# Turning the own query product round, and moving eight negations from ScalarE to VectorE, in an eight-core audio tower

## The chip, the cores and the metric

One Trainium2 chip, eight cores. Every core runs the same program on data of its own; nothing is exchanged between them. The time is the device time of the slowest core in microseconds (us), taken as the median of several executions.

## The reference

The input is a batch of eight sequences, each of 375 frames of 23 numbers. Three layers follow each other:

```
h = batch_norm(relu(windows(x) @ W.T + b))            # 8 x 371 x 128, statistics over the whole batch
h = h + nystrom(layer_norm(layer_norm(h)), x2 = x + attention)
h = h + ffn(layer_norm(h))

# Nystrom attention, 8 heads of 64, 64 landmarks (means over six positions)
attn1 = softmax(q @ k_l.T)     attn2 = softmax(q_l @ k_l.T)     attn3 = softmax(q_l @ k.T)
out   = attn1 @ pinv(attn2) @ (attn3 @ v) + conv33(v)
# pinv: z = x.T / (max column sum * max row sum over the batch), then six times
z = 0.25 z (13 I - xz (15 I - xz (7 I - xz)))

# feed-forward: 128 positions, each with a 128x128 matrix of its own
w   = softmax(scales / (|x_t - pos_n| + 0.1))
out = sum_n w[t, n] * (x_t @ value_weight[n]) @ out_W.T + out_b
```

## The kernel before, in words

Each core computes the first layer for the whole batch, because its normalisation needs all of it, and the softmax of the landmarks (`attn2`) for the whole batch, because the first guess of the pseudo-inverse needs a maximum over it. From there on a core works on its own sequence alone, in three tiles of 126 tokens.

The order of the work on each engine is written out by hand: there is one instruction list per engine (TensorE `pe`, ScalarE `act`, VectorE `dve`, GpSimd `pool`, SyncE `sp`), and semaphores join them. An engine works through its list strictly in order; a wait holds up all that stands behind it on that engine.

**The keys of the own landmarks, `b_own`.** Queries and keys are never formed. `g_q` holds for each head the product of the query and key weights (128 x 128), `landmarks[:, 0, :]` the own 64 landmarks with the channels on the partitions. `b_own` (128 channels x 8 heads x 64 landmarks) is needed by `keys_scores` (line 458), which makes the scores of `attn3`. `own_keys` (434) makes it with one product per head, `g_q` as the stationary weights and 64 landmark columns passing through: four heads right after `landmark_keys(1, p)` (399), ahead of `landmark_scores(2, 0)` and `(3, 1)` (406); the other four after the product that transposes `x` (454, signal `xt_mm`). ScalarE then copies `bank[4]` to `b_own` (881).

**The pseudo-inverse.** `iteration(k)` for k = 1 to 5 runs on 64 x 64 matrices, four pairs of heads at a time. TensorE multiplies (`heads_product`, 454), ScalarE copies the square to `pS2` (`squared`, 911) and the product to `pY` (`stepped`, 927), VectorE makes `pSq` (1390), `pD` (1394), the next `pS` (1410) and `pP` (`new_p`, 1379 and 1382). Between these, the lists hold the other work on the own sequence: `fill` on TensorE (`query_scores`, `e3_transposed` 511, `project` 506, the product `ut` 606, `a1_transposed` 517, `values_projected` 565); the softmax pieces `exponentials1`, `e3_kept`, `a1_kept` on ScalarE; `maxima1`, `less_maxima1`, `sums1` (1362, 1364) and, in round 5, `uw` (1434) on VectorE.

**The norms of the own tiles.** For each of the three tiles of `attn1`, ScalarE takes exponentials (`exponentials1(i)`, 894), VectorE sums them and inverts the sums (`sums1(i)`), GpSimd multiplies (1137), and TensorE transposes the result (`a1_transposed(i)`).

**The low part of the feed-forward weights.** The last stage multiplies in a rounded type, so the weights are held twice: `v_hi` (rounded as loaded) and `v_lo`, the rest. `v_lo` is made in 32 chunks of 128 x 512: first `-v_hi` is written by an engine (`negated`, 858 on ScalarE, 1277 on VectorE), then a DMA from GpSimd's queue adds the original weights to it (`low_added`, 1117), four chunks at a time. `by_dve(c)` says whose chunk it is, and `low_room` (264) holds the waits for the room, since `v_lo` and `v_hi` lie over data of the earlier stages. GpSimd's list has the loads 0 to 4, then the three multiplications of line 1137, then the loads 5 to 7 (chunks 20 to 31). Load k waits until all chunks up to its last have been negated.

**The last stage.** `products(i)` (699 to 701): three products per chunk; VectorE (1537) and ScalarE with GpSimd (1052, 1157) weigh and add them. In tile 0, chunk c waits for load c // 4. This stage begins when the attention is through, at about 83 us.

Of the kernel before, what the change touches and what calls it, by code (L numbers as in the profile page):

```python
# [18 lines left out]
ACT = mybir.ActivationFunctionType  # L19
# [57 lines left out]
def audio_tower(nc, win_in, pack_a_in, pack_b_in, pack_c_in, pack_d_in, wqkt_in, rows_in, vw, out):  # L77
    with ExitStack() as ctx:
        def sb(name, shape, dt=F32, at=ctx):
            return at.enter_context(nc.sbuf_tensor(name, shape, dt))  # L80
# [69 lines left out]
        pY = [sb(f"pY{i}", [P, PAIRS, M], at=early) for i in range(2)]  # L150
        pD = [sb(f"pD{i}", [P, PAIRS, M], at=early) for i in range(2)]
        pS2, pSq, pP, pZ = (sb(n, [P, PAIRS, M], at=early) for n in ("pS2", "pSq", "pP", "pZ"))
        early.close()
        acc = sb("acc", [P, 2, SUMS * GRP, P])
        gw = acc[:, 0, 0:PAIRS, :]
# [45 lines left out]
        def half(k):  # L201
            return slice(64 * (k % 2), 64 * (k % 2) + 64)
# [4 lines left out]
        def cols(i, w=P):  # L207
            return slice(i * w, (i + 1) * w)
# [50 lines left out]


        def by_dve(c):
            return 4 <= c < 14

        def low_room(eng, c):

            eng.wait_ge(s[f"ld_v{c // CPL}"], 16)
            eng.wait_ge(s["h_sum"], 1)
            eng.wait_ge(s["z_mm"], 2)
            if c * CHUNK + CHUNK > FREE_1:
                eng.wait_ge(s["sim2_mm"], TWOS)  # L270
                eng.wait_ge(s["b_mm"], 2)
                eng.wait_ge(s["a_kept"], 1)
            if c * CHUNK + CHUNK > FREE_2:
                eng.wait_ge(s["cs_mm"], TWOS)
# [24 lines left out]
        def _(pe):  # L299
# [131 lines left out]
            landmark_scores(1, 3)  # L431
            for p in range(1, PAIRS):
                landmark_keys(1, p)
            def own_keys(hds):
                for hd in hds:
                    mm = pe.matmul(bank[4][:, cols(hd, M)], g_q[:, hd % 2 * PAIRS + hd // 2, :], landmarks[:, 0, :],
                                   start=True, stop=True)
                mm.then_inc(s["b_mm"], 1)

            pe.wait_ge(s["a_evac_a"], 3)  # L440
            own_keys(range(4))
            pe.wait_ge(s["a_evac_a"], 4)
            pe.wait_ge(s["a_evac_v"], 4)
            pe.wait_ge(s["h_sum"], 1)
# [20 lines left out]

            pe.wait_ge(s["x_done"], 1)
            heads_product(bank[5], x, lambda r, p: ident[r, r], "xt_mm")
            own_keys(range(4, HEADS))
            pe.wait_ge(s["sub2"], 1)
            pe.wait_ge(s["xt_evac"], 1)  # L470
            heads_product(bank[2], xt, lambda r, p: xt[r, p, :], "xx_mm")
# [8 lines left out]

            column_sums(0)
            column_sums(1)
            pe.wait_ge(s["b_evac"], 1)
            keys_scores(0, 5)
            pe.wait_ge(s["x1_evac"], 1)
            pe.wait_ge(s["sub2"], 2)
# [268 lines left out]
        def _(act):  # L755
# [91 lines left out]
            def exponentials2_summed(q, k):  # L847
                act.wait_ge(s["mx2"], q + 1)
                for hd in range(HEADS):
                    at = HEADS * q + hd  # L850
                    ins = act.activation(e2[:, q, hd, :], bank[k][:, cols(hd, M)], ACT.Exp,
                                         bias=msim[:, at:at + 1], accum_out=sums[:, at:at + 1])
                ins.then_inc(s["e2_v"], 1)

            def negated(first, last):
                for c in range(first, last):
                    low_room(act, c)
                    act.activation(v_lo[:, cols(c, GRP), :], v_hi[:, cols(c, GRP), :].bitcast(F32), ACT.Copy, scale=-1.0)\  # L858
                        .then_inc(s["v_neg_a"], 1)
# [14 lines left out]
            exponentials2(0)  # L874
            keep_landmark_keys(1, 2)
            exponentials2_summed(1, 3)
            act.wait_ge(s["xt_mm"], 1)
            act.activation(xt[:], by_block(bank[5][:, 0:PM]), ACT.Copy).then_inc(s["xt_evac"], 1)
            exponentials2(2)
# [12 lines left out]
            def exponentials1(i):  # L892
                act.wait_ge(s["e1_sub"], i + 1)
                act.activation(e1[R, i], e1[R, i], ACT.Exp).then_inc(s["e1_exp"], 1)
# [34 lines left out]
            for k in range(1, ITERS):  # L929
                if k == RESYNC:  # L930
                    act.wait_ge(s["z2_mm"], 1)
                    act.activation(pZ[:], by_block(bank[1][:, 0:PM]), ACT.Copy).then_inc(s["z2_evac"], 1)
                    stepped(k - 1)
                    exponentials1(1)
                    negated(24, 26)
                squared(k)
                if k == 1:
                    act.wait_ge(s["poly_step"], 2)
                    act.wait_ge(s["x_done"], 1)
                    act.activation(pY[0][:], x[:], ACT.Copy, scale=cmx[:, 3:4]).then_inc(s["y0_done"], 1)  # L940
                    convolved(2, 5)
                    exponentials3(1)
                    negated(19, 20)
                if k == 2:
                    exponentials3(2)
                    convolved(3, 6)
                if k == 3:
                    negated(22, 24)
                if k not in (RESYNC, ITERS - 1):
                    stepped(k - 1)  # L950
                if k == 1:
                    negated(20, 21)
                if k == 2:
                    exponentials3(3)
                    negated(21, 22)
                if k == 3:
                    exponentials1(0)
                    e3_kept(0)
                    e3_kept(1)
                if k == 4:  # L960
                    e3_kept(2)
                    e3_kept(3)
                    exponentials1(2)
                    negated(26, 28)
                    act.wait_ge(s["ut_mm"], 1)
                    act.activation(ut[:], by_block(bank[6][:, 0:PM]), ACT.Copy).then_inc(s["ut_evac"], 1)
                if k == 5:
                    negated(28, 30)
                    stepped(k - 1)
                    a1_kept(0)  # L970
                    negated(30, 32)
# [188 lines left out]
        def _(dve):  # L1160
# [223 lines left out]
            for k in range(1, ITERS):  # L1384
                S, D = pS[k % 2], pD[k % 2]
                if k == RESYNC:
                    dve.wait_ge(s["sy_mm"], 1)
                    dve.tensor_copy(S[:], by_block(bank[1][:, 0:PM])).then_inc(s["s_done"], 1)
                dve.wait_ge(s["s_done"], k)
                dve.scalar_tensor_tensor(pSq[:], S[:], cmx[:, 5:6] if k == 1 else 7 / 4, eye(0), ALU.mult, ALU.add)\  # L1390
                    .then_inc(s["sq_done"], 1)
                dve.wait_ge(s["sq_done"], k)
                dve.wait_ge(s["s2_evac"], k + 1)
                dve.scalar_tensor_tensor(D[:], pS2[:], -1 / 4, pSq[:], ALU.mult, ALU.add)\
                    .then_inc(s["d_done"], 1)
                if k == 1:
                    dve.scalar_tensor_tensor(pP[:], pP[:], quarter, eye(1), ALU.mult, ALU.add).then_inc(s["p_done"], 1)
                    maxima3(1)
                    dve.wait_ge(s["p_done"], 1)
                elif k != RESYNC:  # L1400
                    new_p(k - 1)
                if k == 3:
                    less_maxima1(0)
                    maxima1(1)
                if k == 4:
                    sums1(0)
                if k < ITERS - 1 and k != RESYNC - 1:
                    n = k + 1 if k < RESYNC else k
                    dve.wait_ge(s["sn_mm"], n - 1)
                    dve.scalar_tensor_tensor(pS[(k + 1) % 2][:], S[:], cmx[:, 6:7] if k == 1 else 13 / 4,  # L1410
                                             by_block(bank[1][:, 0:PM]), ALU.mult, ALU.add)\
                        .then_inc(s["s_done"], 1)
                if k == 1:
                    maxima3(2)
                    maxima3(3)
                if k == 2:
                    maxima1(0)
                if k == 4:
                    sums1(1)
                if k in (RESYNC - 1, ITERS - 1):  # L1420
                    if k == ITERS - 1:
                        dve.wait_ge(s["e3_exp"], PAIRS)
                        dve.reciprocal(rr3[:], s3[:]).then_inc(s["rr3_done"], 1)
                    new_p(k)
                if k == 3:
                    less_maxima1(1)
                    maxima1(2)
                    less_maxima1(2)
                if k == 4:
                    sums1(2)  # L1430
                if k == 5:
                    dve.wait_ge(s["uw_mm"], 2)
                    dve.wait_ge(s["rr3_done"], 1)
                    dve.tensor_tensor(uw[:], bank[6][:].rearrange("p (a c) -> p a c", c=P),
                                      rr3[:, :, None].to_broadcast([P, PAIRS, P]), ALU.mult).then_inc(s["uw_evac"], 1)
# [188 lines left out]
```

## Time and profile before

| | |
|---|---|
| median of three runs | 159.81 us (159.5 to 174.6) |
| the profiled execution's own time | 159.16 us |
| its span, slowest core | 157.3 us (cores 156.8 to 157.3) |
| granted TensorE clock, all cores | 1.000 |
| busy share of the span | PE 95%, DVE 79%, ACT 75%, POOL 48% |
| instructions on the two sides of TensorE | PE 1268, PEld 1268 |
| chain that ended last, share of the span | PE 63%, DVE 11%, ACT 10%, POOL 5%, DMA 5%, issue 4% |

Engines: PE is TensorE's multiplying, PEld its weight loading, DVE VectorE, ACT ScalarE, POOL GpSimd. The span runs from the first to the last instruction of the program; the execution's own time is 1.86 us more. In a timeline row stand the start, the time from there to the end, the engine and line, the operation with its output and inputs, the shape, the count, and in brackets the idle time of the engine just before and what ended it. "issue" there means that the profile shows nothing that the engine waited for.

### The profile page before, as it was taken

How to read it: one execution, taken by the hardware profiler on the slowest of the kernel's cores; microseconds unless marked ns; L12 is line 12 of the kernel's file. 1: busy time of each engine (PE TensorE's matmuls, PEld its weight loads, DVE VectorE, ACT ScalarE, POOL GpSimd, SP SyncE). 2: the span in 40 equal slices, each digit the busy share in tenths (PEclk: the TensorE clock that was granted, in tenths of full speed). 3: DMA queues.
4: the chain of work that ended last, by engine and by line, in shares of the span. 5: the costliest groups of instructions: out<-in, count | busy, mean ns of one | idle time of the engine just before them, and what ended most of it. 6: DMA issues, size and time to landing. Idle time of an engine off the chain costs nothing.

```text
span 157.3 us, 3772 instructions; the slowest of 8 cores (156.8 to 157.3 us)
## 1 busy us (share of the span) xinstructions
PE 149.5 (95%) x1268; PEld 113.1 (72%) x1268; DVE 123.8 (79%) x409; ACT 118.4 (75%) x362; POOL 75.6 (48%) x87
## 2 busy tenths in 40 slices
PE   7998998999999999978999999999999999999993
PEld 3346965758666677867887788887777877777882
DVE  0068997798988954858437899998999887999891
ACT  3266977678697877674679999888888878887870
POOL 4007810046020010028300049999699985989870
DMA  5999999999999999900799920000000000000000
GB/s 113 192 313 300 285 298 323 331 342 335 304 210 221 210 219 210 206 15 2 117 210 208 221 52 2 0 2 6 0 0 0 0 16 0 2 4 2 0 16 16
DMA packets 4238, 20.87 MB, mean 133 GB/s; under 512 B 469, under 2 KB 1576, under 8 KB 2040
## 3 DMA queue, kind: packets, MB, share of 16 engines
q0 software_dynamic: 2304, 16.78, 43.3%
q1 hardware_dynamic: 1765, 3.75, 9.2%
q8 instruction: 10, 0.16, 0.4%
q10 hardware_dynamic: 150, 0.10, 0.2%
q14 instruction: 9, 0.07, 0.2%
HBM read 20.44 MB, written 0.19 MB: 131 GB/s over the span
## 4 chain that ended last, share of the span: by engine, by line
PE 63%; DVE 11%; ACT 10%; POOL 5%; DMA 5%; issue 4%; SPq 1%; DVEq 0%; POOLq 0%
PE bank L699 10%; PE bank L701 10%; PE bank L700 10%; PE bank L454 8%; POOL acc L1157 5%; PE bank L399 5%; DMA win<-win_in 5%; PE bank L463 2%; PE bank L311 2%; PE bank L506 2%; ACT d L784 2%; PE bank L390 2%; PE bank L645 1%; PE bank L458 1%; DVE big_a L1203 1%
## 5 line engine op out<-in xcount | busy, mean ns | idle before, releaser
L1157 POOL TENSOR_TENSOR acc<-acc,zring 126x512 f32<-126x512 f32 x41 | 53.9, 1331 | 20.0 <-ACT zring L1052 17.7
L1052 ACT ACTIVATE zring<-bank,fa 126x128 f32<-126x128 f32 x168 | 47.5, 395 | 8.5 <-PE bank L701 8.4
L1537 DVE SCALAR_TENSOR_TENSOR acc<-bank,fa,acc 126x128 f32<-126x128 f32 x182 | 49.2, 341 | 2.8 <-PE bank L701 2.7
L699 PE MATMUL bank<-v_hi,xhi 128*126 128x512 f32 x95 | 38.2, 402 | 0.2 <-DVE acc L1534 0.2
L701 PE MATMUL bank<-v_hi,xlo 128*126 128x512 f32 x95 | 37.6, 396 | 0.0
L700 PE MATMUL bank<-v_lo,xhi 128*126 128x512 f32 x95 | 37.4, 394 | 0.0
L699 PEld LDWEIGHTS bank<-v_hi,xhi 128*126 128x126 f32 x95 | 17.7, 187 | 4.9 <-issue 0.9
L701 PEld LDWEIGHTS bank<-v_hi,xlo 128*126 128x126 f32 x95 | 17.7, 186 | 4.3
L700 PEld LDWEIGHTS bank<-v_lo,xhi 128*126 128x126 f32 x95 | 17.7, 187 | 4.0
L1117 POOL DMA_DIRECT2D v_lo<-vw x8 | 7.1, 1048 | 19.1 <-ACT v_lo L858 19.1
L858 ACT ACTIVATE v_lo<-v_hi 128x512 fp32r<-128x512 f32 x22 | 12.8, 623 | 0.0
L1166 DVE BATCH_NORM_STATS2 bnst<-ht 128x6 f32<-128x371 f32 x8 | 4.4, 548 | 8.1 <-ACT ht L764 7.9
L1137 POOL TENSOR_TENSOR e<-e,s 126x512 f32<-126x512 f32 x3 | 3.3, 1102 | 14.6 <-DVE s L1364 14.6
L1100 POOL DMA_DIRECT2D v_hi<-vw x8 | 4.6, 591 | 10.5 <-DMA pack_b<-pack_b_in 10.5
L764 ACT ACTIVATE ht<-bank,pack_a 128x371 f32<-128x371 f32 x8 | 4.6, 571 | 5.1 <-PE bank L311 5.0
L399 PE MATMUL bank<-landmarks,g_k 128*128 128x256 f32 x32 | 8.1, 392 | 0.0
L399 PEld LDWEIGHTS bank<-landmarks,g_k 128*128 128x128 f32 x32 | 5.7, 189 | 1.8 <-issue 1.2
L340 PE MATMUL bank<-pack_b,ht 128*126 128x128 f32 x48 | 6.1, 279 | 0.7 <-DVE ht L1176 0.7
L1127 POOL COPY a_own<-big_a 128x512 f32<-128x512 f32 x1 | 0.6, 632 | 12.0 <-DVE big_a L1248 12.0
L340 PEld LDWEIGHTS bank<-pack_b,ht 128*126 128x126 f32 x48 | 5.7, 189 | 0.9 <-issue 0.8
L303 PE MATMUL bank<-zring 128*128 128x512 f32 x6 | 5.3, 1052 | 1.0 <-DVE zring L1161 1.0
L1052 ACT ACTIVATE acc<-bank,fa 126x128 f32<-126x128 f32 x20 | 5.6, 368 | 0.8 <-PE bank L701 0.6
(232 smaller groups left out, 270.0 us busy)
## 6 DMA issues: line engine op xcount, KB each, us to landing
v_hi<-vw POOLq DMA_DIRECT2D x8, 1024.0 KB, 17.8
v_lo<-vw POOLq DMA_DIRECT2D x8, 1024.0 KB, 15.2
pack_c<-pack_c_in SPq DMA_DIRECT2D x1, 1152.0 KB, 11.2
win<-win_in SPq DMA_DIRECT2D x3, 324.6 KB, 7.3
wqkt<-wqkt_in SPq DMA_DIRECT2D x1, 512.0 KB, 8.8
win<-win_in SPq DMA_DIRECT2D x2, 162.3 KB, 3.9
rows<-rows_in SPq DMA_DIRECT2D x1, 192.0 KB, 11.2
pack_b<-pack_b_in SPq DMA_DIRECT2D x1, 190.5 KB, 8.2
```

The costliest lines, as they stand in the source:

```text
L303: pe.matmul(bank[7][:], zring[:, 0, 0:P], zring[:, 0, None, 0:P].to_broadcast([P, 4, P]), start=True, stop=True)
L340: mm = pe.matmul(bank[DBANK[b]][R, cols(i)], ht[:, b, tile(i)], centre, start=True, stop=True)
L399: mm = pe.matmul(bank[4 + p][:, cols(q, 256)], g_k[:, q * PAIRS + p, :], landmarks[:, 4 * n:4 * n + 4, :], start=True, stop=True)
L454: mm = pe.matmul(to[r, cols(p, M)], left[r, p, :], right(r, p), start=True, stop=True)
L699: pe.matmul(to[R, :], xhi[:, i, :], v_hi[:, cols(c, GRP), :], start=True, stop=False)
L700: pe.matmul(to[R, :], xhi[:, i, :], v_lo[:, cols(c, GRP), :], start=False, stop=False)
L701: pe.matmul(to[R, :], xlo[:, i, :], v_hi[:, cols(c, GRP), :], start=False, stop=True)\
L858: act.activation(v_lo[:, cols(c, GRP), :], v_hi[:, cols(c, GRP), :].bitcast(F32), ACT.Copy, scale=-1.0)\
L1052: ins = act.activation(to, product_bank(i, c)[R, cols(j)], ACT.Copy, scale=fa[R, i, GRP * c + j:GRP * c + j + 1])
L1117: pool.dma_start(v_lo[:, cols(k, n), :], vw[:, cols(k, n), :], accum_op=ALU.add).then_inc(s[f"ld_v{k}"], 16)
L1157: pool.tensor_tensor(to, to, zring[R, n % ZR, :], ALU.add).then_inc(s["accp"], 1)
L1537: dve.scalar_tensor_tensor(to, prod, w, to, ALU.mult, ALU.add).then_inc(s["acc_step"], 1)
```

## The change

1. `b_own` is made the other way round. Two products with the 64 own landmarks as weights and four heads' `g_q` (512 columns) passing through fill the two halves of `bank[4]`, where the first `own_keys` stood. ScalarE copies the bank to `b_tok`, scratch room in the first two blocks of `e3`, ahead of `xt`; after the product that transposes `x`, four transposes bring `b_tok` back into `bank[4]`, where the second `own_keys` stood. `low_room` waits for the two products alone.
2. Chunks 20 to 27 are negated by VectorE: 20 and 21 in round 3, ahead of `less_maxima1(1)`; 22 at the end of round 4; 23 to 27 in round 5, ahead of the last `new_p`. ScalarE drops them, and negates 28 and 29 in round 4 rather than 5.
3. The norms come earlier: `exponentials1(2)` right after `exponentials1(1)`; `sums1(0)` ahead of `pD` of round 4, `sums1(1)` ahead of the next `pS`, `sums1(2)` alone left behind it.

```
-            return 4 <= c < 14
+            return 4 <= c < 14 or 20 <= c < 28
...
-                eng.wait_ge(s["b_mm"], 2)
+                eng.wait_ge(s["b_mm"], 1)
...
-            own_keys(range(4))
+            for q in range(2):
+                mm = pe.matmul(bank[4][half(q), :], landmarks[:, 0, :], g_q[:, q * PAIRS:(q + 1) * PAIRS, :],
+                               start=True, stop=True)
+            mm.then_inc(s["b_mm"], 1)
...
-            own_keys(range(4, HEADS))
+            pe.wait_ge(s["b_evac"], 1)
+            for p in range(PAIRS):
+                t = pe.transpose(bank[4][:, cols(p)], b_tok[:, cols(p)], ident)
+            t.then_inc(s["b_mm"], 1)
...
-            pe.wait_ge(s["b_evac"], 1)
+            pe.wait_ge(s["b_evac"], 2)
             keys_scores(0, 5)
...
             exponentials2_summed(1, 3)
+            act.wait_ge(s["b_mm"], 1)
+            act.activation(b_tok, bank[4][:], ACT.Copy).then_inc(s["b_evac"], 1)
             act.wait_ge(s["xt_mm"], 1)
...
                     exponentials1(1)
-                    negated(24, 26)
+                    exponentials1(2)
...
-                if k == 3:
-                    negated(22, 24)
...
-                if k == 1:
-                    negated(20, 21)
...
-                    negated(21, 22)
...
-                    exponentials1(2)
-                    negated(26, 28)
+                    negated(28, 30)
...
-                    negated(28, 30)
                     stepped(k - 1)
...
                 dve.wait_ge(s["sq_done"], k)
+                if k == 4:
+                    sums1(0)
                 dve.wait_ge(s["s2_evac"], k + 1)
...
                 if k == 4:
-                    sums1(0)
+                    sums1(1)
...
+                if k == 3:
+                    negated(20, 22)
                 if k == 2:
                     maxima1(0)
-                if k == 4:
-                    sums1(1)
...
                         dve.reciprocal(rr3[:], s3[:]).then_inc(s["rr3_done"], 1)
+                        negated(23, 28)
                     new_p(k)
...
                 if k == 4:
                     sums1(2)
+                    negated(22, 23)
```

## Rows read from the trace of the kernel before

**Rows 1.** The chain that ended last, 38 to 46 us: start, time, what.
```profile
39.10 0.75 DVE v_lo L1277 x2
...
45.86 0.65 PE bank L477 x32
```

**Rows 2.** Timeline of PE, 29 to 43 us.
```profile
29.09 0.55 PE L366 MATMUL bank<-pack_b,big_a 128*128 128x128 f32 x3
...
38.29 1.00 PE L436 MATMUL bank<-landmarks,g_q 128*128 128x64 f32 x8
39.29 1.94 PE L406 MATMUL bank<-big_a,landmarks 128*64 128x512 f32 x8
...
41.77 1.10 PE L436 MATMUL bank<-landmarks,g_q 128*128 128x64 f32 x8
```

**Rows 3.** Timeline of ACT, 41 to 45 us.
```profile
41.88 0.38 ACT L878 ACTIVATE xt<-bank 128x256 f32<-128x256 f32 x1 [1.29 <-PE bank L454]
...
42.91 0.60 ACT L881 ACTIVATE b_own<-bank 128x512 f32<-128x512 f32 x1
43.82 0.63 ACT L845 ACTIVATE e<-e 128x512 f32<-128x512 f32 x1 [0.32 <-DVE e L1258]
```

**Rows 4.** Timeline of PE at 68 us: core 6, the slowest.
```profile
68.00 0.49 PE L511 MATMUL bank<-pack_b,e 128*126 128x128 f32 x3 [1.06 <-issue]
68.32 1.04 PE L506 MATMUL bank<-pack_c,rest 128*126 128x128 f32 x8
69.30 0.68 PE L454 MATMUL bank<-pD,pS 64*64 64x64 f32 x16
```

**Rows 5.** The same place on core 5.
```profile
67.35 0.49 PE L511 MATMUL bank<-pack_b,e 128*126 128x128 f32 x3 [0.79 <-issue]
```

**Rows 6.** DMA queues from 57.5 to 65.7 us: packets, MB, share of 16 engines.
```profile
q0 software_dynamic: 235, 1.76, 103.5%
```

**Rows 7.** The same from 65.7 to 66.9 us.
```profile
q8 instruction: 1, 0.02, 4.9%
```

**Rows 8.** Timeline of DVE, 63 to 77 us.
```profile
63.04 0.42 DVE L1382 TENSOR_TENSOR pP<-bank,eyes 128x256 f32<-128x256 f32 x1 [1.11 <-PE bank L454]
...
67.83 0.43 DVE L1394 SCALAR_TENSOR_TENSOR pD<-pS,pSq 128x256 f32<-128x256 f32 x1 [1.49 <-ACT pS L911]
70.03 0.42 DVE L1410 SCALAR_TENSOR_TENSOR pS<-pS,bank 128x256 f32<-128x256 f32 x1 [0.94 <-PE bank L454]
...
71.98 0.70 DVE L1390 SCALAR_TENSOR_TENSOR pSq<-pS,eyes 128x256 f32<-128x256 f32 x1
72.72 1.15 DVE L1394 SCALAR_TENSOR_TENSOR pD<-pS,pSq 128x256 f32<-128x256 f32 x1
...
76.27 0.42 DVE L1382 TENSOR_TENSOR pP<-bank,eyes 128x256 f32<-128x256 f32 x1 [1.98 <-PE bank L454]
```

**Rows 9.** Timeline of POOL, 69 to 76 us.
```profile
69.17 1.04 POOL L1137 TENSOR_TENSOR e<-e,s 126x512 f32<-126x512 f32 x1 [13.47 <-DVE s L1364]
71.36 2.23 POOL L1137 TENSOR_TENSOR e<-e,s 126x512 f32<-126x512 f32 x2 [1.15 <-DVE s L1364]
73.53 1.79 POOL L1117 DMA_DIRECT2D v_lo<-vw  x2
```

**Rows 10.** Timeline of PE, 74 to 78 us.
```profile
74.30 0.68 PE L454 MATMUL bank<-pY,pP 64*64 64x64 f32 x16 [0.53 <-DVE pD L1394]
...
77.18 0.68 PE L454 MATMUL bank<-pY,pP 64*64 64x64 f32 x16
```

**Rows 11.** The instructions that write `v_lo`: ns min/median/max; then their DMAs' landing.
```profile
L1277 DVE TENSOR_SCALAR v_lo<-v_hi x10: 412/420/1221, 28.2 to 39.4; 128x512 fp32r<-128x512 f32 x10
...
DMA to landing us min/median/max: 9.9/15.2/22.1
```

**Rows 12.** The instructions of line 1176, first and last start.
```profile
L1176 DVE TENSOR_SCALAR ht<-ht,bnmv,bnr x6: 344/498/610, 14.5 to 16.5; 128x371 f32<-128x371 f32 x4, 128x125 f32<-128x125 f32 x1, 128x246 f32<-128x246 f32 x1
```

**Rows 13.** Timeline of PE at chunk 20 of tile 0.
```profile
98.46 0.39 PE L699 MATMUL bank<-v_hi,xhi 128*126 128x512 f32 x1
```

More of the change, by code:

```diff
@@ L152, in audio_tower @@
         pS2, pSq, pP, pZ = (sb(n, [P, PAIRS, M], at=early) for n in ("pS2", "pSq", "pP", "pZ"))
+        b_tok = e3[:, 0:2, :].rearrange("p a t -> p (a t)")[:, 0:HM]
         early.close()
@@ L433, in _ @@
                 landmark_keys(1, p)
[L434 to L438, printed above, removed]
             pe.wait_ge(s["a_evac_a"], 3)
-            own_keys(range(4))
+            for q in range(2):
+                mm = pe.matmul(bank[4][half(q), :], landmarks[:, 0, :], g_q[:, q * PAIRS:(q + 1) * PAIRS, :],
+                               start=True, stop=True)
+            mm.then_inc(s["b_mm"], 1)
             pe.wait_ge(s["a_evac_a"], 4)
```

## Prediction

> **What bounds the kernel now.** I read the clock and the cores first: all eight are within half a microsecond of each other at the full granted clock, so one core speaks for all. Then the chain that ended last: 63% of it is TensorE. From about 83 us the chain is the last stage, of which the change touches nothing; a change ahead of it shifts it as a whole. So the question is how much earlier the attention ends, and that is read from two places.
>
> The first is 38 to 46 us, where the own query product stands. There the chain runs through VectorE, which has no gap from its negations at 39.10 until the last column sums start on TensorE at 45.86 [rows 1]. TensorE and ScalarE both wait in this stretch: ScalarE 1.29 us ahead of the copy of `xt` and 0.32 us for VectorE ahead of 43.82 [rows 3].
>
> The second is the pseudo-inverse, 50 to 79 us. Its chain is TensorE's own list up to 66.94, then three other things: 1.06 us in which TensorE waits for nothing that is shown [rows 4]; VectorE's `pS` at 70.03, after which two `sums1` keep `pSq` back until 71.98 [rows 8]; and `pSq` and `pD`, which take 0.70 and 1.15 us rather than 0.42 [rows 8] while GpSimd multiplies two tiles from 71.36 to 73.59 [rows 9]. `pD` ends at 73.87, `new_p` follows, and TensorE's next step starts at 74.30 [rows 10].
>
> **The own query product: nothing on its own path.** Four heads in the old form took 1.00 us. The two new products are four instructions of 64 weight columns and 512 passing ones, of which eight took 1.94 us: 0.9 to 1.0 us by that row [rows 2]. What follows them waits for VectorE's copy at 39.10 anyway. ScalarE's new copy costs what the copy of `b_own` costs, 0.60 us [rows 3], and lies in the 1.29 us of idleness ahead of `xt`; were ScalarE busy there, it would cost the 0.60. The second old product took 1.10 us; three transposes took 0.55, so four take some 0.7 [rows 2]. `b_own` comes 0.2 to 0.4 us sooner, but behind it ScalarE waits for VectorE until 43.82, and the path through VectorE stays. Term: 0, with an end of -0.1 and one of +0.6 if the copy finds no gap.
>
> **What it does to TensorE's instruction list.** The old form is 16 multiplying instructions [rows 2], each with a weight load (the table has as many of the one as of the other): 32. The new one is 4 + 4 transposes, with their loads 16. So from 43 us on everything stands 16 places earlier in the list. That bears on the 1.06 us. In it TensorE stopped one load into a transposition whose inputs were ready, and core 5 stopped at the same instruction, but for 0.79 us [rows 4, 5]: a place fixed in the list, an end that is not. Just ahead of it lies a packet of instructions, 16 KB (the column rounds it to 0.02 MB) on the instruction queue, in the 1.2 us after 65.7; in the 8.2 us before, weight loads alone filled the engines (103.5%), with no such packet [rows 6, 7]. I read this as TensorE running out of fetched instructions while the fetch stood behind the weights. The weights' traffic is not changed, so the fetch should land at the same time, 68.00; but TensorE runs dry 16 instructions later, and so does 5 more of the transposition (0.32 us from its start to the next line's) and 11 of the 16 of `project(1)` (0.98 us to the start of the product behind it, so 0.67) ahead of it [rows 4]. That is nearly the whole hole; what is left behind it is 0.3 us of `project(1)`, and TensorE comes to the product of 69.30 at 68.3. Bounds: -1.0, and 0 if the fetch moves with the place.
>
> A rule stands against this reading. The Trainium skill (Runtime: NRT & Kernel Launch, Instruction fetch mechanics) says that instructions come in 16 KiB blocks and that crossing into the next is mostly hidden. The packet's size agrees with the trace; the 1.06 us do not look hidden. By the rule this term is 0, and the time is that of the rival "the hole stays" below.
>
> **Norms moved.** `sums1(0)` now starts right behind `pSq` of round 4, at 66.34, in the 1.49 us that VectorE idles before `pD` [rows 8]. Now it stands behind `pD`, and GpSimd starts 0.91 us after that one's end (68.26 to 69.17) [rows 8, 9]; so GpSimd multiplies tile 0 from 67.25 to 68.3. `pD` is ready by 67.83 at the latest; the `pD` at 72.72 ended 0.28 us after GpSimd did, so I let this one end at 68.3 + 0.28 = 68.56, 0.3 later than now. TensorE, ready at 68.3, starts the product at 68.62 rather than 69.30: -0.7. `pS` keeps its distance of 0.73 and starts at 69.35, to end at 69.77. One `sums1` stands behind it, not two (two fill the 1.53 us from 70.45 to 71.98, so 0.77), and one negation (0.42 [rows 11]): `pSq` can start at 70.95 rather than 71.98. GpSimd has one tile left here, not two; it takes 1.05 us and keeps back `pSq` or `pD` to about 72.25. `pD` ends at 72.55, `new_p` at 72.9, TensorE starts at 72.98 against 74.30: -1.32. Its own list is through at 73.77 today (0.53 before 74.30) and at 73.1 then, less the 0.2 by which a modelled end overruns the next start (68.49 against 68.32 [rows 4]): the lower end is -1.4. With the hole unchanged the same steps start from 70.03 and end at 73.68: -0.6.
>
> **Negations moved.** Those taken from ScalarE save nothing: it waits for TensorE behind each. 20 and 21 cost VectorE 0.75 us (the pair in [rows 1]) in an idle gap of 1.11 [rows 8]. The five in round 5 stand ahead of the last `new_p`, and TensorE waits for that. Today VectorE idles 1.98 us there [rows 8], and after its `new_p` at 76.27 TensorE has other work until 77.18 [rows 10]. In the new times they start at 72.97; TensorE wants the result at 72.98 + 2.88 = 75.86, so `new_p` must start by 75.4, and there are 2.45 us. Five alone take 4 x 0.33 + 0.42 = 1.75, the 0.33 being the distance of the pair in [rows 1]. Queued behind them: `new_p`, for which TensorE waits, then `uw`, whose reader stands behind the step of 77.18. But GpSimd starts issuing load 5 as soon as chunk 23 is done. The nearest rows for that are VectorE's 371-wide operations beside the issues of the first weights, 468 to 610 ns where 125 columns take 344 [rows 12]: I take 0.15 us for each of four, 2.35 in all, inside the cover. Ends: 1.75, and 6.1 at the dearest negation, 1.22 us each [rows 11].
>
> Load 5 starts at 73.4 as now (73.53); loads 6 and 7 at 75.4 and 76.3. At the slowest landing of the trace, 22.1 us [rows 11], load 5 is there at 95.5; chunk 20 is wanted at 98.46 less the gain [rows 13]. Hidden, with 1.6 us to spare.
>
> **The sum.** 0 - 0.7 (hole and `pD` of round 4) - 0.6 (one sum and one multiplication out of round 5) = -1.3 on the profiled execution's 159.16: 157.9. The shown runs near it, 159.5 and 159.81, lie 0.3 to 0.65 above it; with 0.45 of that, 158.3. The negation ahead of `pSq`, 0.4, is in it.
>
> **Rivals.** *The hole stays*: the fetch moves with the place, or the 1.06 us has another cause. For it: only one hole of that size is in the trace. -0.6, 159.0. *Nothing comes of it*: GpSimd's earlier multiplications stop `pD` of round 4 and both operations of round 5 as today, and the first term is absent; 159.3 to 159.6, taken as 159.5. *Slower*: the negations of round 5 lose against GpSimd's issue. At more than 0.49 us each they pass the cover of 2.45, from there one for one, and at 3.8 us in all (0.75 each) the gain is gone. At 0.84, about midway between 420 and 1221 [rows 11], they end at 77.2, TensorE's step starts at 77.6 rather than 77.18: +0.4, 160.0; at the dearest, +2.3, 161.9. For it: 1.15 beside GpSimd [rows 8]; against it: that was a multiplication, and beside issues the rows show 0.6 at most.
>
> A rule of the Trainium skill speaks for this rival (SBUF — State Buffer, Who interferes with whom): VectorE in its two-port mode and GpSimd exclude each other for a whole instruction, and descriptors from GpSimd's queue are caught by it too. By the rule one issue stops one negation outright; the half-slowed 468 to 610 ns do not look like a full stop.
>
> **How the numbers follow.** Forecast 0.50, the hole stays 0.26, nothing 0.10, slower 0.14. The range runs from -1.4 with nothing added for the runs (157.76), less the 0.3 by which the two shown runs differ, 157.4, to the slower case's first price with 0.2 of the same spread, 160.2; outside lie the dearest negations, 0.1 or so. A measurement here tells about 2% (3.2 us) from no change. Faster by that needs 156.6, beyond every case: 0.03. Slower by that needs 163, beyond the dearest negation: 0.03.
>
> **What would show it.** TensorE's unexplained wait near 68 us gone or short, and lying inside line 506's place rather than at the transposition; `pD` of round 4 stretched to about 1 us; in round 5 only one of `pSq` and `pD` stretched; the step of 74.30 near 73.0; the five negations ended by 75.5 and no wait of TensorE for `new_p` behind them. Wrong, if the hole has moved with its length, or if TensorE waits for VectorE near 76.

## The result, and the profile after

The changed kernel takes 158.15 us (median of five runs, 157.94 to 158.29) against 159.81 before. The ratio is 0.9906, 95% interval 0.9884 to 0.9928: 1.1 to 1.9 us, inside the forecast's range and close to its 158.3. The profiled execution took 157.94 us with a span of 156.1; its eight cores lie between 155.1 and 156.1 us at the full granted clock (mean 0.997 or more). In some runs of the first four experiments below several cores were disturbed; there the cores at the full clock are read, and two of the four have no ratio.

The page of the changed kernel gives the shares of the chain that ended last:

```profile
PE 71%; ACT 10%; DVE 9%; DMA 5%; issue 2%; SPq 1%; DVEq 0%
```

TensorE's share of the chain is 71% where it was 63%, but that is not the gain. Eight points would be over 12 us, and the time fell by under 2. Five of them are GpSimd's (line 1157 before), which lie in the last stage, of which the change touches nothing. By which engine the chain runs through that stage differs between kernels: the shortest run below has TensorE at 65% and GpSimd at 5% again. What was gained has to be read from distances in the stretch that was changed.

**The stretch that moved.** One distance serves as ruler in all kernels: from the first square of round 4 (`S` by `S`, ahead of the transposition) to the last of the steps that the forecast followed, the `pY` product of 77.18 [rows 10]. TensorE of the changed kernel, core 0 (start, duration, line, operation, count, idle before):

```profile
65.97 0.68 PE L453 MATMUL bank<-pS 64*64 64x64 f32 x16
66.58 0.55 PE L513 MATMUL bank<-pack_b,e 128*126 128x128 f32 x3
66.97 1.25 PE L508 MATMUL bank<-pack_c,rest 128*126 128x128 f32 x8
68.47 0.68 PE L453 MATMUL bank<-pD,pS 64*64 64x64 f32 x16 [0.25 <-DVE pD L1393]
...
72.29 0.65 PE L567 MATMUL bank<-pack_c,ut 64*64 64x128 f32 x8
73.04 0.68 PE L453 MATMUL bank<-pY,pP 64*64 64x64 f32 x16
...
75.91 0.68 PE L453 MATMUL bank<-pY,pP 64*64 64x64 f32 x16
```

From 65.97 to 75.91 is 9.94 us, and it is 9.94 or 9.95 on all eight cores. Before it was 10.93 on core 6 (66.25 to 77.18), 10.93 to 10.94 on cores 0, 3, 4 and 7, 11.20 and 11.21 on two cores with a longer unexplained wait, and 10.65 on core 5. So the stretch gained **1.0 us**, where the forecast had 1.3. The transposition (line 513, was 511 in [rows 4]) now follows the square without a gap. What is left of the hole lies inside the product behind it, line 508, as core 5 shows:

```profile
66.61 0.71 PE L508 MATMUL bank<-pack_c,rest 128*126 128x128 f32 x5
67.65 0.49 PE L508 MATMUL bank<-pack_c,rest 128*126 128x128 f32 x3 [0.32 <-issue]
```

The forecast held a packet of instructions responsible. Its start fits the end of the gap. Instruction queue of the kernel before, core 6 from 65.7 to 65.9 us, then core 5 from 64.8 to 65.0 us:

```profile
q8 instruction: 1, 0.02, 29.7%
```

```profile
q8 instruction: 1, 0.02, 28.6%
```

TensorE goes on at 68.00 on core 6 and at 67.35 on core 5 [rows 4, 5]: where the packet starts 0.9 us earlier, the gap ends 0.65 us earlier. On every core with a gap, before, after and in the first three experiments below, TensorE goes on 2.2 to 2.5 us after the packet's start. After the change the packet did not move. Instruction queue of the changed kernel, core 0, 65.0 to 65.7 us (packets, MB, share of 16 engines); the same window of the same core before holds the same row:

```profile
q8 instruction: 1, 0.02, 8.5%
```

VectorE of the changed kernel in this stretch, core 0:

```profile
66.09 0.69 DVE L1359 TENSOR_REDUCE s<-e 126x8 f32<-126x512 f32 x1
...
67.12 1.30 DVE L1393 SCALAR_TENSOR_TENSOR pD<-pS,pSq 128x256 f32<-128x256 f32 x1
...
70.53 0.43 DVE L1274 TENSOR_SCALAR v_lo<-v_hi 128x512 fp32r<-128x512 f32 x1
70.87 1.27 DVE L1387 SCALAR_TENSOR_TENSOR pSq<-pS,eyes 128x256 f32<-128x256 f32 x1
...
72.52 0.42 DVE L1379 TENSOR_TENSOR pP<-bank,eyes 128x256 f32<-128x256 f32 x1
...
72.94 1.74 DVE L1274 TENSOR_SCALAR v_lo<-v_hi 128x512 fp32r<-128x512 f32 x5
75.00 0.42 DVE L1379 TENSOR_TENSOR pP<-bank,eyes 128x256 f32<-128x256 f32 x1 [0.33 <-PE bank L453]
```

And GpSimd there:

```profile
67.10 1.04 POOL L1134 TENSOR_TENSOR e<-e,s 126x512 f32<-126x512 f32 x1 [11.66 <-DVE s L1361]
...
70.54 1.32 POOL L1134 TENSOR_TENSOR e<-e,s 126x512 f32<-126x512 f32 x1 [0.16 <-DVE s L1361]
73.88 0.92 POOL L1114 DMA_DIRECT2D v_lo<-vw  x1 [2.02 <-DVE v_lo L1274]
```

Read the two side by side. The sum moved into the idle gap lets GpSimd start at 67.10, just ahead of `pD` at 67.12; GpSimd ends at 68.14, `pD` at 68.42, 0.28 us after it, and TensorE starts at 68.47. In round 5 one multiplication is left, at 70.54; it meets the negation of chunk 22 at 70.53, takes 1.32 rather than 1.04, and `pSq` ends 0.28 us after it, at 72.14. The five negations take 1.74 us, and `new_p` behind them waits for TensorE (0.33), not TensorE for it.

**The own query product.** ScalarE of the changed kernel, core 0:

```profile
40.15 0.64 ACT L880 ACTIVATE e<-bank 128x512 f32<-128x512 f32 x1
41.60 0.38 ACT L882 ACTIVATE xt<-bank 128x256 f32<-128x256 f32 x1 [0.81 <-PE bank L453]
```

The new copy of 40.15 lies in the idle time ahead of `xt`, of which 0.81 us is left (1.29 before [rows 3]). The chain still runs through VectorE, from its negations at 38.82 to the column sums at 45.58: 6.76 us, as from 39.10 to 45.86 [rows 1].

**What the runs hold beyond that.** Averaged over the eight cores, the square of round 4 starts 0.28 us earlier in the profiled execution after, and the last step 1.31 us earlier. The 0.28 us are there already at 38.82 on core 0 (39.10 on core 6 before [rows 1]), where the changed work has barely begun. They are not the change's: three runs below ("Nine in round 5" and the two after it) have the changed own query product ahead of this square too, and there it starts at 66.15, 66.06 and 66.13 us on average, no earlier than the 65.94 of the kernel before.

### The profile page after: what moved, and what is told of

Same layout as the page of the kernel before. It is cut to its first block, busy times and chain, and to the rows that moved or that the text cites. A ratio compares the mean times of both kernels' runs of the same rounds, so it can differ in the third digit from the quotient of the medians.

```text
span 156.1 us, 3757 instructions; the slowest of 8 cores (155.1 to 156.1 us)
## 1 busy us (share of the span) xinstructions
PE 149.1 (95%) x1260; PEld 111.6 (71%) x1260; DVE 127.3 (82%) x417; ACT 114.3 (73%) x355; POOL 76.0 (49%) x87
## 4 chain that ended last, share of the span: by engine, by line
PE 71%; ACT 10%; DVE 9%; DMA 5%; issue 2%; SPq 1%; DVEq 0%
PE bank L701 13%; PE bank L703 13%; PE bank L702 13%; PE bank L453 9%; DMA win<-win_in 5%; PE bank L400 5%; PE bank L462 2%; ACT d L786 2%; PE bank L391 2%; PE bank L647 1%; PE bank L508 1%; PE bank L457 1%; DVE big_a L1200 1%; ACT ht L781 1%; DVE pD L1393 1%
## 5 line engine op out<-in xcount | busy, mean ns | idle before, releaser
L1274 DVE TENSOR_SCALAR v_lo<-v_hi 128x512 fp32r<-128x512 f32 x18 | 7.8, 488 | 0.9 <-PE bank L360 0.8
L860 ACT ACTIVATE v_lo<-v_hi 128x512 fp32r<-128x512 f32 x14 | 8.1, 627 | 0.0
L453 PEld LDWEIGHTS bank<-pS 64*64 64x64 f32 x128 | 4.3, 134 | 2.9 <-issue 1.7
L931 ACT ACTIVATE pY<-bank 128x256 f32<-128x256 f32 x6 | 2.3, 382 | 5.4 <-PE bank L453 5.3
## 6 DMA issues: line engine op xcount, KB each, us to landing
v_lo<-vw POOLq DMA_DIRECT2D x8, 1024.0 KB, 15.1
```

The lines of the kernel that those rows point to most:

```text
L453: mm = pe.matmul(to[r, cols(p, M)], left[r, p, :], right(r, p), start=True, stop=True)
L1274: dve.tensor_scalar(v_lo[:, cols(c, GRP), :], v_hi[:, cols(c, GRP), :].bitcast(F32), -1.0, None, ALU.mult)\
```

## The experiments

Two theories were set against each other. **Fetch:** TensorE runs out of instructions at a fixed place in its list, because the next packet of them stands behind the weights' traffic. A shorter list brings more work ahead of that place, and `pD` of round 4 then takes the hole's place. **Rival:** the hole belongs to something else in the list or in VectorE's order, and the gain comes from the norms and negations alone. The last four experiments ask what the negations and the new order cost, and what they leave on the table.

### The product alone

The kernel before with only the own query product changed.

```diff
...
-            own_keys(range(4))
+            for q in range(2):
+                mm = pe.matmul(bank[4][half(q), :], landmarks[:, 0, :], g_q[:, q * PAIRS:(q + 1) * PAIRS, :],
+                               start=True, stop=True)
+            mm.then_inc(s["b_mm"], 1)
...
-            own_keys(range(4, HEADS))
+            pe.wait_ge(s["b_evac"], 1)
+            for p in range(PAIRS):
+                t = pe.transpose(bank[4][:, cols(p)], b_tok[:, cols(p)], ident)
+            t.then_inc(s["b_mm"], 1)
...
```

> The kernel before with the own query product turned round, and nothing else of the change. Theory (instructions run out behind the weights' traffic): TensorE's list is 16 shorter there, so the unexplained wait near 68 us shrinks from 1.06 to 0.1 to 0.3 us and lies inside the line of project(1); the product behind it starts 1.0 us earlier relative to round 4's square, round 5 keeps its two sums and both stretched operations, and the time falls by 0.8 to 1.0 us (ratio about 0.994). Rival (the wait belongs to that transposition, or the whole gain is the norms'): the wait stays at 1.06 and the time does not move (ratio 0.999 to 1.001).

TensorE, core 4:

```profile
65.67 0.68 PE L453 MATMUL bank<-pS 64*64 64x64 f32 x16
...
67.85 0.68 PE L453 MATMUL bank<-pD,pS 64*64 64x64 f32 x16
...
72.86 0.68 PE L453 MATMUL bank<-pY,pP 64*64 64x64 f32 x16 [0.53 <-DVE pD L1398]
...
75.74 0.68 PE L453 MATMUL bank<-pY,pP 64*64 64x64 f32 x16
```

The ruler reads 10.07 us, 0.87 less than at the common hole before (on core 1, where 0.32 us of the gap are left inside line 508, it reads 10.34 for 11.20); `pD` took 0.42. The step of 72.86 waits 0.53 us for round 5, as at 74.30 before [rows 10]. Ratio 0.9952 (0.9933 to 0.9971). A step that costs nothing on its own path, 25 us ahead of the hole, carries 0.87 us: the rival falls.

### The rest alone

The changed kernel with the old own query product put back (the reverse of the diff above): only norms and negations are moved.

> The changed kernel with the old own query product: norms and negations moved, TensorE's list as long as before. Theory: the wait of 1.06 us is there again at the transposition; pD of round 4 is stretched but ends inside that wait; the gain is only that of one sum and one multiplication less in round 5, 0.6 us (ratio about 0.996). Rival (the wait had no part in it): the whole gain of 1.0 to 1.3 us (ratio about 0.992).

TensorE, core 6:

```profile
66.08 0.68 PE L454 MATMUL bank<-pS 64*64 64x64 f32 x16
67.55 0.49 PE L511 MATMUL bank<-pack_b,e 128*126 128x128 f32 x3 [0.79 <-issue]
...
76.29 0.68 PE L454 MATMUL bank<-pY,pP 64*64 64x64 f32 x16
```

The hole is back at the transposition, so the moved norms don't touch it. The ruler reads 10.21 us at a wait of 0.79; core 5 before had the same wait [rows 5] and 10.65. So 0.44 us come from the rest alone; at a wait of 1.34 us it is 0.45 (10.75 on core 2, 11.20 on core 1 before). A single time, 159.03 us, gives no ratio. The parts alone make 0.87 + 0.44 = 1.31, together 1.0: with the hole gone, `pD` takes 1.30 beside GpSimd, and that is what the product then waits for; with the hole there, the same slow `pD` lay hidden in it.

### The list padded again

The changed kernel with the first four of the eight 64x64 products of `xt` done twice (two multiplying instructions and two loads each), the computation otherwise as it was: TensorE's list is again as long as before at this place.

```diff
+            for hd in range(4):
+                pe.matmul(bank[5][half(hd), cols(hd // 2, M)], x[half(hd), hd // 2, :], ident[half(hd), half(hd)],
+                          start=True, stop=True)
             heads_product(bank[5], x, lambda r, p: ident[r, r], "xt_mm")
```

> The changed kernel with 16 instructions put back into TensorE's list: four of the eight 64 by 64 products that transpose x are done twice, at a place near 41 us where VectorE sets the end (0.3 us of TensorE's time). Theory: the wait near 68 us comes back to about 1.06 us, at the transposition, and the time rises by 0.4 to 0.6 us over the changed kernel (ratio about 0.994 to 0.996). Rival: nothing but 0.3 us of covered work is added, the wait stays at 0.2 to 0.3 and the time is that of the changed kernel (ratio about 0.991).

TensorE, core 0:

```profile
65.49 0.68 PE L453 MATMUL bank<-pS 64*64 64x64 f32 x16
67.23 0.49 PE L516 MATMUL bank<-pack_b,e 128*126 128x128 f32 x3 [1.06 <-issue]
...
75.97 0.68 PE L453 MATMUL bank<-pY,pP 64*64 64x64 f32 x16
```

The hole returns to the transposition (line 516 here) with its old 1.06 us, some 25 us behind the repeated products. The ruler reads 10.48, 0.54 more than the changed kernel (core 1, with a gap of 0.80 us: 10.22); ratio to the kernel before 0.9966 (0.9945 to 0.9986). In each of the five kernels read for it so far (before, after and these three) the gap lies at the same count of TensorE's instructions, multiplications and loads together: 715 of the one and 716 of the other stand ahead of it.

### Load 4 later

The kernel before with the low load 4 (chunks 16 to 19) issued behind GpSimd's three multiplications, so that its traffic no longer stands ahead of the fetch. TensorE's list is that of before.

```diff
-            for k in range(VLOADS - 3):
+            for k in range(VLOADS - 4):
                 low_added(k)
...
-            for k in range(VLOADS - 3, VLOADS):
+            for k in range(VLOADS - 4, VLOADS):
                 low_added(k)
```

> The kernel before with one line of GpSimd's list moved: the low load 4 (chunks 16 to 19) is issued behind the three multiplications instead of ahead of them, so that the weights' traffic ends some 5 us before the place of the wait; TensorE's list is untouched. Theory: the packet of instructions comes in time and the wait near 68 us is gone or under 0.3 us: 0.8 to 1.0 us faster (ratio about 0.994). Load 7 then lands near 98 us, wanted at 103. Rival (the wait is tied to the place in the list, not to the traffic): 1.06 us stay and the time does not move.

TensorE, core 4, and the instruction queue of that core from 62.8 to 63.6 us:

```profile
65.85 0.68 PE L454 MATMUL bank<-pS 64*64 64x64 f32 x16
66.46 0.55 PE L511 MATMUL bank<-pack_b,e 128*126 128x128 f32 x3
...
67.93 0.68 PE L454 MATMUL bank<-pD,pS 64*64 64x64 f32 x16
...
75.81 0.68 PE L454 MATMUL bank<-pY,pP 64*64 64x64 f32 x16
```

```profile
q8 instruction: 1, 0.02, 11.3%
```

No packet of any queue starts from 63.6 to 66.9 us here, where the weights' traffic before goes on past 66.9 on the same core; the packet of instructions comes about 2 us earlier than before, and the hole is gone with the list unchanged: 2.08 us from the square to the product where it was 3.05, 9.96 on the ruler, -0.97. At 2.5 us after its start near 62.9 the packet is there by 65.4, before TensorE comes to the place at 66.46. A single time, 159.09 us, gives no ratio here either. Together with the padded list this shows both halves of the theory: the place is fixed by the list, the end by the traffic.

The Trainium skill (Runtime: NRT & Kernel Launch, Instruction fetch mechanics) says that crossing into the next 16 KiB block is mostly hidden. Hidden it is in this last run; in the kernel before it cost 0.79 to 1.35 us on every core.

### The negations alone

The kernel before with the negations of chunks 20 to 27 moved to VectorE as in the change, and nothing else.

```diff
-            return 4 <= c < 14
+            return 4 <= c < 14 or 20 <= c < 28
...
+                if k == 3:
+                    negated(20, 22)
...
+                        negated(23, 28)
...
+                    negated(22, 23)
```

> The kernel before with the negations of chunks 20 to 27 given to VectorE at the places of the change, and nothing else; the norms stay. Theory: ScalarE gains nothing by it; the wait of 1.06 us near 68 us stays; the negation of chunk 22 stands in the chain ahead of round 5's pSq and costs 0.2 to 0.4 us, the five in round 5 nothing: 0.2 to 0.4 us slower from round 4's square to the last step of y (ratio 1.001 to 1.003). Rival (the relief of ScalarE pays): 0.2 us or more faster.

VectorE, then TensorE, core 0:

```profile
72.38 0.54 DVE L1270 TENSOR_SCALAR v_lo<-v_hi 128x512 fp32r<-128x512 f32 x1
72.84 1.26 DVE L1383 SCALAR_TENSOR_TENSOR pSq<-pS,eyes 128x256 f32<-128x256 f32 x1
```

```profile
74.99 0.68 PE L454 MATMUL bank<-pY,pP 64*64 64x64 f32 x16 [0.99 <-DVE pD L1387]
```

Ratio 1.0034 (1.0022 to 1.0047), ruler +0.44 (66.49 to 77.87). All of it is the one negation of chunk 22: it stands ahead of `pSq`, and TensorE's wait at this step grows from 0.53 [rows 10] to 0.99. The five negations took 1.74 us here too, and `new_p` behind them still waited 0.33 us for TensorE. So the moved negations bring nothing by themselves, and one of the eight costs.

### Nine in round 5

The changed kernel with chunks 28 to 31 on VectorE as well: nine negations ahead of the last `new_p`, against the forecast's cover of 2.45 us.

```diff
-            return 4 <= c < 14 or 20 <= c < 28
+            return 4 <= c < 14 or 20 <= c < 32
...
-                        negated(23, 28)
+                        negated(23, 32)
```

> The changed kernel with chunks 28 to 31 negated by VectorE too, so that nine negations stand ahead of the last new_p instead of five. Theory (cover of about 2.45 us, then one for one): nine take 9 x 0.335 = 3.0 us, new_p ends 0.4 to 0.6 us after TensorE wants it, and TensorE waits for it ahead of the last step: 0.4 to 0.6 us slower than the changed kernel (ratio to before about 0.994). Rival (the negations lose against GpSimd's issues of the loads): 0.5 us each and more, over 1.5 us slower than the changed kernel.

VectorE, TensorE and GpSimd, core 0 (one view for each), and the row of the tile `v_lo` for GpSimd's issues (ns min/median/max):

```profile
73.92 3.08 DVE L1272 TENSOR_SCALAR v_lo<-v_hi 128x512 fp32r<-128x512 f32 x9
```

```profile
77.39 0.68 PE L453 MATMUL bank<-pY,pP 64*64 64x64 f32 x16 [0.42 <-DVE pP L1377]
```

```profile
74.87 4.06 POOL L1112 DMA_DIRECT2D v_lo<-vw  x3 [2.02 <-DVE v_lo L1272]
```

```profile
L1112 POOL DMA_DIRECT2D v_lo<-vw x8: 864/1068/2262, 36.0 to 77.7; - x8
```

The ruler reads 10.43, 0.49 more than the changed kernel; ratio to the kernel before 0.9959 (0.9943 to 0.9975). Nine take 3.08 us, 0.31 to 0.34 apart, so none lost to the issue beside it. They are 1.34 us longer than the five, and TensorE pays 0.49 of that: if what lies beyond the cover is paid one for one, the cover is about 2.6 us, near the forecast's 2.45. It was GpSimd's issue that lost: 2.26 us instead of 0.86, its end at 77.13, 0.13 us after the last negation's at 77.00.

### The changed kernel with load 4 later

The edit of "Load 4 later" made on the changed kernel: with the hole gone by other means, what is left of the change's gain?

> The changed kernel with the low load 4 issued behind the three multiplications. Theory: the rest of the unexplained wait (0.2 to 0.3 us inside project(1)) goes, but the stretched pD of round 4 ends last there, so the product behind it starts at the same time: 0 to 0.1 us. Rival (the rest of the wait still sets the end): 0.25 us faster.

TensorE, core 0:

```profile
65.39 0.68 PE L453 MATMUL bank<-pS 64*64 64x64 f32 x16
...
66.39 1.04 PE L508 MATMUL bank<-pack_c,rest 128*126 128x128 f32 x8
67.89 0.68 PE L453 MATMUL bank<-pD,pS 64*64 64x64 f32 x16 [0.46 <-DVE pD L1393]
...
75.33 0.68 PE L453 MATMUL bank<-pY,pP 64*64 64x64 f32 x16
```

The last 0.2 us inside line 508 are gone (1.04, was 1.25), and the wait for `pD` grows by as much (0.25 to 0.46): 9.94 on the ruler, no gain. Ratio to the kernel before 0.9933 (0.991 to 0.9956). In the changed kernel GpSimd's multiplication sets the end of this step.

### Load 4 later and two steps more

On top of the last one (`summed1` and `inverted1` are the two halves of `sums1`): the reciprocal of tile 0's sums behind `pD` of round 4, so that GpSimd can't start ahead of it, and the negation of chunk 22 out of the way of `pSq`, as a sixth in round 5.

```diff
                 if k == 4:
-                    sums1(0)
+                    summed1(0)
...
                 if k == 4:
+                    inverted1(0)
                     sums1(1)
...
-                        negated(23, 28)
+                        negated(22, 28)
...
                     sums1(2)
-                    negated(22, 23)
```

> As the run with load 4 later, and two more edits: the reciprocal of the first sum behind pD of round 4, so that GpSimd's multiplication starts after pD and not beside it; and the negation of chunk 22 put with the five of round 5. Theory: pD of round 4 takes 0.42 us instead of 1.30, the product behind it starts 0.5 us earlier, pSq of round 5 starts behind one sum alone: 0.5 to 0.6 us faster than the changed kernel (ratio to before 0.986 to 0.988), six negations still inside the cover. Rival (something else ends last there): no faster than the changed kernel.

VectorE, then TensorE, core 6:

```profile
67.89 0.43 DVE L1399 SCALAR_TENSOR_TENSOR pD<-pS,pSq 128x256 f32<-128x256 f32 x1 [0.34 <-ACT pS L915]
...
70.62 0.38 DVE L1393 SCALAR_TENSOR_TENSOR pSq<-pS,eyes 128x256 f32<-128x256 f32 x1
...
72.85 2.07 DVE L1274 TENSOR_SCALAR v_lo<-v_hi 128x512 fp32r<-128x512 f32 x6
```

```profile
66.75 0.68 PE L453 MATMUL bank<-pS 64*64 64x64 f32 x16
...
68.72 0.68 PE L453 MATMUL bank<-pD,pS 64*64 64x64 f32 x16
...
72.53 0.65 PE L567 MATMUL bank<-pack_c,ut 64*64 64x128 f32 x8
73.02 0.63 PE L453 MATMUL bank<-pY,pP 64*64 64x64 f32 x16
...
75.86 0.68 PE L453 MATMUL bank<-pY,pP 64*64 64x64 f32 x16
```

157.84 us, ratio 0.9882 (0.9862 to 0.9902), the lowest ratio of all kernels here. `pD` takes 0.43 and `pSq` 0.38 where they took 1.30 and 1.27, and no product waits for VectorE. The ruler reads 9.11, 0.83 less than the changed kernel, more than the 0.5 to 0.6 expected: 0.53 in round 4, 0.3 behind it. Two things are changed at once here, so their shares in round 5 are not told apart.

## Why the prediction was right, and where it missed

**Own query product, on its own path: 0.** So it was: the copy took 0.64 us in idle time, and the chain through VectorE kept its 6.76 us. One reading of the forecast is wrong here, and nothing hangs on it: what stands at 39.10 in [rows 1] is VectorE's negations, not its copy.

**The hole.** Right in cause and place: the remainder lies in line 508, and the four tests above move it, bring it back and remove it as a fetch behind the weights' traffic would have it. As a term it was **mis-sized**: the product came 2.50 us behind the square where the forecast had 68.62 - 66.25 = 2.37 and the kernel before 3.05, so -0.55, not -0.7. GpSimd started 1.13 us behind the square (67.10), not 1.00, and `pD`, which ends 0.28 us behind it, set the product's start. The 0.28 was right; the time at which the moved sum and its reciprocal let GpSimd go was 0.13 too early.

**Round 5.** The second mis-sized term, -0.6: measured 4.57 us from that product to the step of 73.04, where it was 5.00, so **-0.43**. The forecast left GpSimd's last multiplication at 1.05 us and put the one negation ahead of `pSq` at its own 0.42. The two met, and the multiplication took 1.32 with `pSq` behind it. It was VectorE, not TensorE's list, that set 73.04: `new_p` ended at 72.94. The list alone would have let the step start about 0.49 us after its last line, as at 73.02 in the last experiment, so near 72.78. The pattern that only one of `pSq` and `pD` is stretched came as forecast.

**The negations of round 5.** Hidden, as forecast, but for another reason than the 0.15 us each that were added for GpSimd's issue: they lost nothing (1.74 us, the forecast's lower end), and the issue lost instead. The rival in which they lose at 0.75 to 1.22 us each is refuted by five and by nine. The rule that was weighed there, the Trainium skill (SBUF — State Buffer, Who interferes with whom), that the two exclude each other for a whole instruction, agrees with the trace in that one of the two waits: beside nine negations the issue took 2.26 us and ended 0.13 us after the last, beside five it took 0.92 and ended 0.12 us after it (74.80 and 74.68). What failed was taking the 468 to 610 ns of [rows 12] as the nearest price for these negations. The dearest negation [rows 11], from which this rival took its upper price, is no case of it either. VectorE of the kernel before, core 6:

```profile
33.11 1.22 DVE L1277 TENSOR_SCALAR v_lo<-v_hi 128x512 fp32r<-128x512 f32 x1
```

It ran beside an addition of GpSimd (line 1131, 32.99 to 34.04 us), not beside an issue.

**Loads.** Hidden: the landings are 9.3, 15.1 and 21.8 us (minimum, median, maximum) against 9.9, 15.2 and 22.1 [rows 11], and no wait for `v_lo` stands among TensorE's.

**The sum.** In the trace -1.0 instead of -1.3; in the runs -1.5 by the ratio. That the time came so near, 158.15 for 158.3, is luck: about half a microsecond that the changed steps don't explain made up for the 0.3 by which they fell short. The other kernels' ratios, taken on 159.8, follow the ruler: -0.77 for -0.87 (the product alone), -1.07 for -1.0 (the changed kernel with load 4 later), -1.89 for -1.83 (load 4 later and two steps more), +0.54 for +0.44 (negations alone). Only the changed kernel's own ratio stands apart, and its interval (-1.15 to -1.85) just leaves -1.0 out. In the profiled execution 0.28 us of such an excess lie ahead of the changed work, where the later runs with the same work have none. What the traces show as the change's own is 1.0 us; why its runs were shorter than that was not tried and stays open.

## What to carry to other kernels

An unexplained wait at the same instruction on every core, with different lengths, is a place in the list: count the instructions to it, look for a packet on the instruction queue behind heavy traffic, and try both a shorter list and an earlier end of the traffic. When a hole goes, ask what it was hiding: here a step that a moved sum had slowed from 0.42 to 1.30 us, and which cost nothing until then. Filling an engine's idle gap with work that releases another engine can slow the very operation that ends the gap; let the release follow that operation.

## What the runs showed of the hardware that was not expected

- The exclusion between VectorE's negations and GpSimd's issue of a load has a fixed loser in these traces: the negations kept 0.31 to 0.34 us from start to start, while the issue took 0.92 us beside five and 2.26 beside nine, where the shortest took 0.86.
- A multiplication on GpSimd of 1.04 us alone took 1.32 beside a VectorE negation that started 0.01 us ahead of it, and operations of VectorE with two inputs from memory (`pD`, `pSq`) ended 0.28 us after it, taking 1.30 and 1.27 us instead of 0.42. The other way round, the negation of 1.22 us started 0.12 us behind an addition of GpSimd and ended 0.29 us after it.
- Sixteen instructions fewer on TensorE, 25 us ahead, were worth 0.87 us. Where TensorE stood still, it went on 2.2 to 2.5 us after a packet of instructions had started.
